# Later wait for the odd operands' codes, later load of the next x, earlier third weight chunk and first statistics

**Profiler page.** The page is one execution under the profiler, slowest core; times in us unless marked ns, Lnnn a source line. Parts: engine busy times, 40 slices in busy tenths (PEclk is TensorE's granted clock), DMA queues, the critical chain, the costliest instruction groups (busy, mean ns, idle before and its releaser), DMA issues.

```text
span 4230.0 us, 59733 instructions
## 1 busy us (share of the span) xinstructions
PE 4068.8 (96%) x19504; PEld 3082.7 (73%) x19504; DVE 2748.8 (65%) x2717; ACT 2085.1 (49%) x2248; POOL 367.3 (9%) x119
## 2 busy tenths in 40 slices
PE   6999999999999999999999999999999999999999
PEld 5966689666896668866688667886678866788666
DVE  4378743887538874388654886548864488645885
ACT  1256622666226652266532764327642366523664
POOL 2100021000210011100121001110011100111001
PEclk9999999999999999999999999999999999999999
DMA  6566556665566655766556664566655666566665
GB/s 241 221 196 191 181 213 233 182 196 169 205 246 184 188 163 218 249 179 192 165 219 237 192 191 162 215 225 196 188 182 216 220 192 176 183 229 218 187 185 175
DMA packets 285124, 845.86 MB, mean 200 GB/s; under 512 B 50232, under 2 KB 128824, under 8 KB 263840
## 3 DMA queue, kind: packets, MB, share of 16 engines
q1 hardware_dynamic: 280240, 840.53, 60.7%
q10 hardware_dynamic: 4608, 1.58, 0.1%
HBM read 625.70 MB, written 235.14 MB: 204 GB/s over the span
## 4 chain that ended last, share of the span: by engine, by line
PE 71%; DMA 8%; issue 7%; DVE 7%; SPq 4%; ACT 3%; DVEq 0%; POOL 0%; ACTq 0%; POOLq 0%
PE ps L519 12%; PE ps L521 11%; PE ps L520 11%; PE ps L551 6%; PE ps L590 5%; PE ps L575 5%; PE ps L596 5%; DMA R<-r_scratch 5%; PE ps L591 5%; PE ps L577 5%; PE ps L670 4%; DVE R L949 3%; DVE nmax L932 1%; SPq L318 1%; DVE attn L956 1%
## 5 line engine op out<-in xcount | busy, mean ns | idle before, releaser
L932 DVE TENSOR_REDUCE nmax<-ps 128x1 f32<-128x1024 f32 x768 | 937.8, 1221 | 305.0 <-PE ps L551 300.4
L789 ACT ACTIVATE p<-ps 128x1024 f32<-128x1024 f32 x768 | 789.5, 1028 | 657.8 <-PE ps L577 657.3
L949 DVE TENSOR_TENSOR R<-p,R 128x1024 fp32r<-128x1024 f32 x768 | 949.4, 1237 | 168.2 <-ACT R L792 161.1
L519 PE MATMUL ps<-R 128*128 128x512 f32 (+1 forms) x2880 | 1013.4, 352 | 16.5 <-POOL R L1154 5.9
L521 PE MATMUL ps<-R 128*128 128x512 f32 (+1 forms) x2880 | 1005.4, 349 | 0.0
L520 PE MATMUL ps<-R 128*128 128x512 f32 (+1 forms) x2880 | 1005.1, 349 | 0.0
L792 ACT ACTIVATE R<-ps 128x1024 fp32r<-128x1024 f32 x768 | 785.7, 1023 | 0.0
L1154 POOL TENSOR_TENSOR R<-wraw,R 128x1536 fp32r<-128x1536 f32 x97 | 360.4, 3715 | 3692.5 <-ACT R L780 3692.5
L519 PEld LDWEIGHTS ps<-R 128*128 128x128 f32 x2880 | 548.6, 190 | 96.3 <-DVE R L1027 8.1
L590 PE MATMUL ps<-R,V 128*65 128x512 f32 x1536 | 613.6, 399 | 2.8 <-ACT attn L780 1.9
L591 PE MATMUL ps<-R,V 128*64 128x512 f32 x1536 | 608.8, 396 | 0.0
(11 more groups left out here) (58 smaller groups left out, 2241.2 us busy)
## 6 DMA issues: line engine op xcount, KB each, us to landing
R<-q_scratch SPq DMA_DIRECT2D x96, 1024.0 KB, 6.8
R<-r_scratch SPq DMA_DIRECT2D x576, 128.0 KB, 5.4
wraw<-in_wqkv SPq DMA_DIRECT2D x74, 768.0 KB, 5.2
q_scratch<-R SPq DMA_DIRECT2D x48, 1024.0 KB, 4.5
k_scratch<-R SPq DMA_DIRECT2D x48, 1024.0 KB, 5.0
r_scratch<-R SPq DMA_DIRECT2D x48, 1024.0 KB, 5.6
R<-k_scratch SPq DMA_DIRECT2D x192, 256.0 KB, 4.0
R<-k_scratch SPq DMA_DIRECT2D x96, 512.0 KB, 5.6
```

The lines of the kernel that those rows point to most:

```text
L519: pe.matmul(out, a[0], b[0], start=first, stop=False)
L789: act.activation(p32[:, u % 2, :], D(u % 2), ACT.Exp, scale=SCALE).then_inc(probs_ready, 1)
L932: dve.tensor_reduce(nmax[:, e, j:j + 1], D(1) if spare and j % 2 else D(2), AX_X, ALU.max, negate=True).then_inc(max_taken, 1)
L949: dve.tensor_tensor(Pl[u % PROBS], p32[:, u % 2, :], Ph[u % PROBS], ALU.subtract).then_inc(lo_ready, 1)
```

**Old kernel.**

- time, median of 3: 4238.63 us
- profiled execution: 4231.75 us, span 4230.0 us
- mean granted TensorE clock: 0.987
- TensorE busy: 4068.8 us (96%)
- VectorE busy: 2748.8 us (65%)
- ScalarE busy: 2085.1 us (49%)
- GpSimd busy: 367.3 us (9%)
- loads of the first x, six of 512 KB: issued from 0.7 to 3.2 us, landed after 3.4/6.5/8.4 us (min/median/max)
- loads of x and of the residual, 3072 KB: landed after 11.2 us (median)

**Reference program.**

```
def layer(x, Wqkv, bqkv, Wproj, bproj, rel_h, rel_w):
    q, k, v = heads(groupnorm32(x) @ Wqkv + bqkv)          # 12 heads, 1024 tokens
    bias = einsum(q, rel_h)[..., :, None] + einsum(q, rel_w)[..., None, :]
    attn = softmax(q @ k.T / 8 + bias)
    return x + (attn @ v) @ Wproj + bproj
x = layer(x, L0...); x = layer(x, L1...)                    # layer 0 has no bqkv
```

**Change tried.** Four edits. TensorE waits for the codes of the odd head's K1 ahead of the first score step that reads them, not ahead of the pair loop. The load of the next pass's x, issued in the last pair of heads, moves from behind the even head's last bias rows to behind the odd head's. The third weight chunk is loaded at the end of the pass before (for the first pass: ahead of the copies of the code tables), not after the three small bias loads of its own pass; a wait for the last one stands at the end. VectorE's first statistics no longer wait for the constants.

```diff
@@ load queue, pair(): @@
-                else:
-                    sp.wait_ge(pv_done, STEPS * (HEADS * lb + 6) + PROBS)
-                    sp.sem_inc(gate, 1)
-                    sp.wait_ge(copied, 16 * (lb + 2))
-                    sp.sem_inc(gate, 1)
-                    sp.dma_start(xT[:, :, :], state[bass.ds(lb + 1, 1)].rearrange(...)).then_inc(x_loaded, 16)
                 if not first:
                     store_recips(lb, p - 1, g - 1)
                     load_recips(lb, p - 1, g - 1)
...
                     load_set(1, p + 1)
                 else:
+                    sp.wait_ge(pv_done, STEPS * (HEADS * lb + 6) + PROBS)
+                    sp.sem_inc(gate, 1)
+                    sp.wait_ge(copied, 16 * (lb + 2))
+                    sp.sem_inc(gate, 1)
+                    sp.dma_start(xT[:, :, :], state[bass.ds(lb + 1, 1)].rearrange(...)).then_inc(x_loaded, 16)
                     load_chunk(lb, lb // B, QKV_CHUNKS + 2)
@@ load queue, before and in the loop over passes @@
             load_chunk(0, 0, 1)
+            load_chunk(0, 0, 2)
             sp.wait_ge(xs_ready, CT)
...
                 sp.dma_start(projb[:, :], ...).then_inc(small, 16)
-                load_chunk(lb, layer, 2)
                 sp.dma_start(row_table, ...).then_inc(tables, 16)
...
                         sp.dma_start(dst.rearrange("a p s -> p (a s)"), resid[:, m, :]).then_inc(stored, 16)
+                load_chunk(lb + 1, following, 2)
             sp.wait_ge(stored, 32 * CT * LAYERS * B + 16)
+            sp.sem_inc(gate, 1)
+            sp.wait_ge(w_loaded[0], 16 * (CHUNKS // 2 * LAYERS * B + 2))
             sp.sem_inc(gate, 1)
@@ TensorE, pair(): @@
                             if not (last_pair and f == 2):
+                                if p == 0 and t + AHEAD == STEPS and part == 0:
+                                    pe.wait_ge(score_codes[1], 16 * (lb + 1))
                                 scores(f % 2, g + f // 2, 2 * g + f, (t + AHEAD) % STEPS, s + AHEAD, part)
@@ TensorE, ahead of the loop over pairs @@
                 pe.wait_ge(ones_ready, lb + 1)
-                pe.wait_ge(score_codes[1], 16 * (lb + 1))
                 pe.sem_inc(gate, 1)
@@ VectorE, ahead of the loop over passes @@
-            dve.wait_ge(consts, 48)
             for c in range(CT):
                 dve.wait_ge(first_loaded[c], 16)
                 x_stats(0, c, first_x)
```

More of the change, by code:

```diff
@@ L387, in pair @@
                     load_max_ops(1, p + 1)
-                else:
-                    sp.wait_ge(pv_done, STEPS * (HEADS * lb + 6) + PROBS)
-                    sp.sem_inc(gate, 1)
-                    sp.wait_ge(copied, 16 * (lb + 2))
-                    sp.sem_inc(gate, 1)
-                    sp.dma_start(xT[:, :, :], state[bass.ds(lb + 1, 1)].rearrange("a (m p) s -> p (a m) s", p=P)).then_inc(x_loaded, 16)
                 if not first:
@@ L418, in pair @@
                 else:
+                    sp.wait_ge(pv_done, STEPS * (HEADS * lb + 6) + PROBS)
+                    sp.sem_inc(gate, 1)
+                    sp.wait_ge(copied, 16 * (lb + 2))
+                    sp.sem_inc(gate, 1)
+                    sp.dma_start(xT[:, :, :], state[bass.ds(lb + 1, 1)].rearrange("a (m p) s -> p (a m) s", p=P)).then_inc(x_loaded, 16)
                     load_chunk(lb, lb // B, QKV_CHUNKS + 2)
```

**Effect.** New time over old: 0.9878, so faster.

The changed kernel takes 4177.17 us (median of 4 runs, 4170.05 to 4182.74), the kernel before 4236.36 us beside it (4 runs, 4215.83 to 4244.13). The ratio is 0.9878, with a 95% interval of 0.9854 to 0.9902: about 52 us less, between 42 and 62. The profiled execution took 4170.05 us.

A forecast was written before the change was run, and what follows sets the result against it. TensorE was taken to bound the kernel (busy 96% of the span), so only waits could be won back: 30 + 6 + 8 + 2 = 46 us off 4238.6, about 4193 us, range 4177 to 4212.

The forecast's parts named there:

- the wait for the odd head's codes: In every image, a score step waits for odd-head codes it doesn't read: 36.2 us over eight images.
- The idle time: At the stalled score step: only step 0's exponentials would still hold it, winning 3.8 us an image, 30 us in all.
- The clock: Matmuls after the stall: 0.63 instead of 0.39 us; about 1.5 us more per image if the clock holds, half counted, 6 us.
- The start: VectorE's first statistics could end near 13 us, TensorE's sums then wait for the constants, about 15.2 instead of 23.3: 8 us.
- The third weight chunk: Its earlier load wins nothing: TensorE's 5.9 us wait follows from ScalarE, held until 71.54 us by small bias loads.
- The later load of x: Takes an 11.2 us transfer out of the way of the row of maxima: at most 3.6 us, 2 counted.
- The feared opposite: x transfer and chunk delay the last odd head's sums; output projection waits 88 us in all, about 4281 us; slower 0.02.

**Why the prediction was right, and where a term was too small.**

The prediction was 46 us less, 4193 us in a range of 4177 to 4212, and faster with a chance of 0.95; measured were about 52 us less (42 to 62), at 4177 us, the lower end of the range. The direction and the main cause were right, one term was too small, and one small term was worth nothing.

**The main cause is the wait for the odd head's codes.** Before the change it stood in front of the third score step of every pass, which doesn't read them, and held TensorE for 36.2 us over eight passes. The kernel before with only this wait moved took 4184.21 us against 4228.13 (44 us between the medians; 48 by the ratio, interval 32 to 64); the changed kernel with only this wait put back took 4223.88 us, no measurable difference to the kernel before (ratio 0.9994, 0.9969 to 1.0019).

**The idle time was sized right.** The prediction took the exponentials of step 0 as what would hold the third step in place of the codes, and so reckoned that 30 us of the 36.2 would go. The way from the first to the third score step fell from 55.9 to 25.0 us over the eight passes, by 30.9 us, and what ends the wait now is indeed ScalarE's second exponential, 0.7 us in each pass.

**The clock was sized too small.** The prediction saw matmuls of 0.63 us instead of 0.39 behind the stall, took it as 1.5 us a pass, and counted half of that, 6 us in all, since the clock might fall even so. The halving is what failed: the clock stayed up in all eight passes, and the 40 matmuls from the third score step on take 78.6 us over the eight passes instead of 90.4, 11.8 us less, close to the full 1.5 a pass. Before the change the granted clock had fallen at the stall to the lower of its two levels (1.2 instead of 2.4 GHz) in every pass, and longer in some than in the first: ten microseconds around the step were granted 0.83 of the clock there, 0.66 in three of the other passes. That the idle time is what lowers it was shown by filling it: with 14 matmuls of no use put into the stall, which stayed as long as it was, the clock stayed at 1.00 in all eight passes and the kernel took 4218.71 us, 13.5 us less than before (3 to 24). There the 40 matmuls took 74.9 us, 15.5 us less than before: that is what the low clock had cost. The changed kernel gives some 4 us of it back; among its matmuls, which start earlier, a wait for VectorE's row maximum is new (0.27 us of idle time in each pass). The Trainium skill ("TensorE: Matmul & The Clock Gate", Part 1, "What's actually happening") puts it so: "the default state is throttled, and activity releases the throttle". This case's traces agree, as far as they go: with 3.9 us of idle time in the first pass the clock fell, with 1.09 us in the filled kernel (1.6 at most in its other passes) and 0.67 us in the changed one it didn't.

**The start came as reckoned.** Taking the constants away from VectorE's first statistics was to bring 8 us, since TensorE's own wait for the constants, until 15.2 us, would then be the next limit. TensorE's first sums stand at 15.20 us, and the first projection matmul at 30.04 instead of 38.10 us: 8.1 us. This is read from the traces. Timed, with the codes' wait in its old place, the kernel took 4223.88 us without VectorE's wait for the constants and 4234.44 with it, with overlapping intervals (ratios 0.9994 and 1.0008 to the kernel before).

**The third weight chunk brought nothing, as reckoned.** The argument was that ScalarE is held by the small bias loads behind the table copies, not by the chunk. It still waits 31.88 us for them (31.04 before), and TensorE still waits 6.1 us for the chunk (5.9 before).

**The later load of x brought nothing, where 2 us were counted.** It took the wait for the row of maxima away (3.6 us before, gone after), but a wait of the value matmuls for ScalarE grew from 1.9 to 5.2 us: the last pair's next limit lay right behind. The load of x and the chunk moved without the other two edits gave 4234.44 us against 4228.13, a ratio of 1.0008 (0.9990 to 1.0026). The feared opposite, a late transfer of the last odd head's sums, didn't come: in the first pass x was sent at 488.02 us and the odd head's sums at 502.64 us.

The terms as measured make 30.9 + 11.8 + 8.1 = 50.8 us, and the timed difference is 52 us (42 to 62). The two profiled executions differ by more, 4230.0 - 4168.3 = 61.7 us. By their mean granted clocks, 0.987 and 0.994, they lost some 55 and 25 us of full-speed time, 30 us apart; 19.9 of these lie in the ten microseconds around the third steps. The other 10 us or so are clock lost elsewhere, by this estimate about what is left between 61.7 and 50.8.

**What to carry to other kernels.**

Price a stall of TensorE twice: by its idle time, and by the granted clock of the microseconds behind it, in every repetition and not only in the first. Read what the clock cost from how long the same matmuls take: of 19.9 us of granted clock lost around the stalls, 11.8 us came back. Before counting a removed wait in full, look for what ends next, here a wait of 0.7 us for an exponential in one place, and a copy of ScalarE that took back a whole gain in another. A wait belongs ahead of the first instruction that reads the data, not ahead of the loop that will read it some time.

**What was not expected of the hardware.**

Adding work made the kernel faster: 112 matmuls more, and 13.5 us less (3 to 24), since they kept the clock up through a stall that stayed as long.

The spread from run to run goes with the clock, too. Of the 29 executions of the kernel before, the fastest took 4210.08 us at a mean granted clock of 0.992, the slowest 4254.39 us at 0.982: 44 us, where one hundredth of such a span is 42 us. The six fastest had 0.988 to 0.992, the six slowest 0.982 to 0.986. No run shows what makes the clock differ between executions of one kernel. A profiled execution with few low stretches elsewhere flatters a change, which is why 61.7 us between two traces and 52 us between the timed runs can both stand.
